# A graph layer on one core: who copies the second range's sums out of PSUM

**Trace summary.** How to read it: one execution, slowest core, us unless ns; L and a number is a source line. 1 busy time by engine, 2 the same in 40 slices (tenths; PEclk the granted TensorE clock), 3 DMA queues, 4 the chain that set the end, 5 groups by cost and what they waited for, 6 DMA issues and landing times.

```text
span 679.9 us, 15525 instructions
## 1 busy us (share of the span) xinstructions
PE 600.1 (88%) x3784; PEld 492.2 (72%) x3784; DVE 640.3 (94%) x2644; ACT 563.6 (83%) x1535; POOL 485.5 (71%) x520
## 2 busy tenths in 40 slices
PE   2001389999999999999999999999999999999997
PEld 2001367888888888888888888888888888888876
DVE  6992769999999999999999999999999999999994
ACT  3103168999999999999999999999999999999995
POOL 7185777777777777777777777777777777777740
PEclk9555599999999999999999999999999999999999
DMA  8013126666665566666566666666666656666552
GB/s 242 10 27 98 37 73 178 158 167 175 179 176 166 158 178 173 179 176 176 164 162 176 175 178 174 162 166 174 178 178 170 168 161 177 177 176 171 158 140 89
DMA packets 89068, 105.41 MB, mean 155 GB/s; under 512 B 13046, under 2 KB 80630, under 8 KB 89050
## 3 DMA queue, kind: packets, MB, share of 16 engines
q1 hardware_dynamic: 72630, 79.11, 37.2%
q0 software_dynamic: 16000, 24.90, 18.3%
q10 hardware_dynamic: 420, 1.21, 0.5%
HBM read 64.35 MB, written 40.81 MB: 155 GB/s over the span
## 4 chain that ended last, share of the span: by engine, by line
DVE 37%; POOL 36%; issue 17%; PE 4%; DMA 3%; ACT 2%; DVEq 0%; SPq 0%; POOLq 0%; ACTq 0%
POOL x_far L516 35%; DVE y L867 11%; DVE hit L748 6%; DVE stats L575 6%; DVE stats L826 3%; DVE key L629 2%; DVE found L624 2%; DVE zT L846 2%; PE ps L1123 1%; DMA x_far<-in_x_dram,src_table 1%; DVE recip L857 1%; ACT h L1035 1%; PE ps L1099 1%; DMA e_src<-in_src_dram 1%; DVE ln L831 1%
## 5 line engine op out<-in xcount | busy, mean ns | idle before, releaser
L516 POOL DMA_INDIRECT x_far<-in_x_dram,src_table x462 | 446.3, 966 | 144.0 <-issue 139.9
L1035 ACT ACTIVATE h<-x_in,ln 128x96 f32<-128x96 f32 x780 | 304.5, 455 | 0.0
L1123 PE MATMUL ps<-Waug,zT 97*128 97x97 f32 x1584 | 213.3, 271 | 0.0
L1123 PEld LDWEIGHTS ps<-Waug,zT 97*128 97x128 f32 x1584 | 209.8, 192 | 2.8 <-DVE zT L846 0.2
L1029 ACT ACTIVATE h<-x_far,ln 128x96 f32<-128x96 f32 x462 | 192.0, 458 | 17.0 <-DVE ln L837 15.4
L748 DVE TENSOR_SCALAR hit<-node,far_n 128x360 f32<-128x360 f32 (+3 forms) x462 | 191.2, 437 | 0.1
L867 DVE SCALAR_TENSOR_TENSOR y<-ps,recip,x_in 128x96 f32<-128x96 f32 x792 | 188.9, 304 | 0.2
L1099 PE MATMUL ps<-ident,h 128*97 128x128 f32 x792 | 143.2, 290 | 7.3 <-ACT h L1035 4.0
L1001 ACT ACTIVATE zT<-ps 97x384 f32<-97x384 f32 x198 | 94.3, 476 | 22.1 <-PE ps L1106 20.2
L575 DVE BATCH_NORM_STATS2 stats<-x_in 128x6 f32<-128x192 f32 x396 | 110.2, 344 | 0.0
L1099 PEld LDWEIGHTS ps<-ident,h 128*97 128x97 f32 x792 | 95.0, 164 | 17.4 <-ACT h L1035 3.6
(11 more groups left out here) (128 smaller groups left out, 321.4 us busy)
## 6 DMA issues: line engine op xcount, KB each, us to landing
x_in<-in_x_dram SPq DMA_DIRECT2D x132, 288.0 KB, 3.3
out_dram<-y SPq DMA_DIRECT2D x132, 288.0 KB
x_far<-in_x_dram,src_table POOLq DMA_INDIRECT x462
packed<-zeros ACTq DMA_DIRECT2D x3, 394.7 KB
e_dst<-in_dst_dram SPq DMA_DIRECT2D x1, 525.0 KB, 4.5
e_src<-in_src_dram SPq DMA_DIRECT2D x1, 525.0 KB, 5.4
packed<-pairs,rank_i POOLq DMA_INDIRECT x12, 3.2
wpairs<-packed,start_i POOLq DMA_INDIRECT x6, 4.5
```

The source lines that it names most:

```text
L516: pool.indirect_dma_start(out=x_far[:, r, t, :], out_offset=None, in_=x, in_offset=bass.IndirectOffsetOnAxis(ap=src_table[:, s, t:t + 1], ...
L1035: done = act.activation(h[:, r, k, 0:D], x_in[:, r, w, t * D:t * D + D], ACT.Relu, bias=L[:, 2, k:k + 1], scale=L[:, 1, k:k + 1])
L1123: last = pe.matmul(ps[:, 4 + w, t * A:(t + 1) * A], zT[:, w, t * P:(t + 1) * P], Waug[:, :], start=True, stop=True)
```

**Old kernel.**

| what | before |
|---|---|
| median of 3 runs | 684.98 us (683.1 to 686.38) |
| the profiled execution's own time | 681.66 us |
| its span | 679.9 us |
| VectorE busy | 640.3 us (94%) |
| TensorE busy | 600.1 us (88%) |
| ScalarE busy | 563.6 us (83%) |
| GpSimd busy | 485.5 us (71%) |
| chain that ended last, share of GpSimd's gathers (L516) | 35% |
| chain that ended last, share of "issue" | 17% |

**Computes.**

```python
def reference(x, src, dst, W, b):
    h = jnp.maximum(_layernorm(x), 0.0)                 # x: [100000, 96]
    messages = h[src] @ W + b                           # 150000 edges
    out = segment_sum(messages, dst, num_segments=N)
    deg = segment_sum(ones, dst, num_segments=N)
    return x + out / clip(deg, 1.0)[:, None]
```

**Modification.** In the steps with ring position 0 and 1 all stays as it is. In the steps with ring position 2 ScalarE copies range 1 as well, behind the h tiles of range 2, and VectorE copies nothing. The counts that TensorE waits for are adapted: per round of three steps ScalarE makes 10 copies and VectorE 2.

```diff
+ACT_COPIES = 10
+DVE_COPIES = 2
 ...
 # VectorE
-                    copy_zT(it, r, first and r == 0)
+                    if r < RING - 1:
+                        copy_zT(it, r, first and r == 0)
 ...
 # ScalarE
-            def copy_zT(s, w, first):
-                if w == DVE_COPY:
+            def copy_zT(s, r, w, first):
+                if w == DVE_COPY and r < RING - 1:
                     return
 ...
                         if w > 0:
-                            copy_zT(s, w - 1, first and r == 0)
+                            copy_zT(s, r, w - 1, first and r == 0)
                         elif r > 0 or not first:
-                            copy_zT(s - 1, GROUP - 1, first and r == 1)
+                            copy_zT(s - 1, (r - 1) % RING, GROUP - 1, first and r == 1)
 ...
 # TensorE
-            def zT_taken(s, w):
-                if w == DVE_COPY:
-                    pe.wait_ge(zT_copied, s + 1)
+            def zT_taken(it, r, w):
+                if w == DVE_COPY and r < RING - 1:
+                    pe.wait_ge(zT_copied, it * DVE_COPIES + r + 1)
                 else:
-                    pe.wait_ge(zT_ready, s * (GROUP - 1) + w + (w < DVE_COPY))
+                    pe.wait_ge(zT_ready, it * ACT_COPIES + r * (GROUP - 1) + w + (w < DVE_COPY or r == RING - 1))
```

More of the change, by code:

```diff
@@ L1038, in body @@
                         if w > 0:
-                            copy_zT(s, w - 1, first and r == 0)
+                            copy_zT(s, r, w - 1, first and r == 0)
                         elif r > 0 or not first:
-                            copy_zT(s - 1, GROUP - 1, first and r == 1)
+                            copy_zT(s - 1, (r - 1) % RING, GROUP - 1, first and r == 1)
             broken = iterations(act, body, lambda: edges_broken(act))
-            copy_zT(STEPS - 1, GROUP - 1, False)
+            copy_zT(STEPS - 1, RING - 1, GROUP - 1, False)
             with act.If(broken != 0):
@@ L1082, in _, with previous, sums @@
             pe.matmul(ps[0:1, 0, 0:2], ones[:, 0:1], flag[:, 0:2], start=True, stop=True).then_inc(faults_summed, 1)
-            def zT_taken(s, w):
-                if w == DVE_COPY:
-                    pe.wait_ge(zT_copied, s + 1)
-                else:
-                    pe.wait_ge(zT_ready, s * (GROUP - 1) + w + (w < DVE_COPY))
-            def sums(s, r, w, first):
+            def zT_taken(it, r, w):
+                if w == DVE_COPY and r < RING - 1:
+                    pe.wait_ge(zT_copied, it * DVE_COPIES + r + 1)
+                else:
+                    pe.wait_ge(zT_ready, it * ACT_COPIES + r * (GROUP - 1) + w + (w < DVE_COPY or r == RING - 1))
+            def previous(it, r):
+                return (it, r - 1) if r > 0 else (it - 1, RING - 1)
+            def sums(it, r, w, first):
+                s = it * RING + r
                 pe.wait_ge(h_ready, s * GROUP + w + 1)
@@ L1095, in sums @@
                 if not first:
-                    zT_taken(s - 1, w)
+                    zT_taken(*previous(it, r), w)
                 for t in range(TILES):
@@ L1114, in sums, with product @@
                               start=False, stop=True).then_inc(z_ready, 1)
-            def product(s, w, first):
-                zT_taken(s, w)
+            def product(it, r, w, first):
+                s = it * RING + r
+                zT_taken(it, r, w)
                 if not first:
@@ L1128, in body @@
                 for r in range(RING):
-                    s = it * RING + r
                     for w in range(GROUP):
-                        sums(s, r, w, first and r == 0)
+                        sums(it, r, w, first and r == 0)
                         if w > 0:
-                            product(s, w - 1, first and r == 0)
+                            product(it, r, w - 1, first and r == 0)
                         elif r > 0 or not first:
-                            product(s - 1, GROUP - 1, first and r == 1)
+                            product(*previous(it, r), GROUP - 1, first and r == 1)
             broken = iterations(pe, body, lambda: edges_broken(pe))
-            product(STEPS - 1, GROUP - 1, False)
+            product(STEPS // RING - 1, RING - 1, GROUP - 1, False)
             with pe.If(broken != 0):
```

**Forecast.** The prediction took GpSimd's gather chain, 585.6 us of the span, to set the pace. Sum: 685.0 + 0 in the loop, + 0.3 in the tail, some tenths back: 685.0 us, between 681.5 and 688.5 us.

**Effect.** Change in run time: +1.8%.

| what | before | after |
|---|---|---|
| median | 683.62 us (6 runs, 682.8 to 686.38) | 696.61 us (6 runs, 694.34 to 698.45) |
| ratio, 95% interval | | 1.0181 (1.0154 to 1.0207) |
| the profiled execution's own time | 681.66 us | 698.45 us |
| its span | 679.9 us | 696.7 us |
| the 462 gathers, busy together | 446.3 us | 461.7 us |

The change costs 13.0 us of the median, or 1.8%. The profiled executions lie 16.8 us apart in their spans.

The account below looks back on a forecast made before the run.

Parts of the forecast that it names:

- GpSimd's gathers are the chain that sets the time, and VectorE only just keeps up: Loop: the gather chain sets the pace; at the end VectorE waits 0.61 us for gathered rows.
- the chain of 585.6 us: GpSimd's 462 gathers, from 70.16 us to the last one's end at 655.72 us, claimed a chain of its own.
- + 0 in the loop: Loop term: next step's h tiles start about when they did, GpSimd's wait for them stays empty; 0 us change.
- VectorE's 12 us buy nothing: Loop: 22 of VectorE's 66 copies go, 0.54 us each, 12 us in all; it then waits for gathered rows instead.
- ScalarE takes the additional copy into its waits: Every third step: ScalarE's waits, 0.20 + 0.28 = 0.48 us, are just the size of its additional copy.
- the tail pays 0.3 us: After the last gather: ScalarE's additional 0.48 us stands before the last range's h tiles; + 0.3 us in the sum.
- The strongest way to the other side: Rival: ScalarE can't fold the copy into its waits; 22 x 0.48 = 10.5 us, 695.5 us; slower by over 0.5%: 0.11.

**Why the prediction was wrong.**

Main cause: the copy's departure shortened VectorE's row of work by 0.46 us in every third step. This shifted its compares, the operations that make the 0/1 matrices, against GpSimd's gathers, so that about one gather in three steps took 1.57 us instead of 0.94 (21 gathers of 1.5 us and more; none before). The 462 gathers, which set the pace, took 461.7 us instead of 446.3, and the span grew from 679.9 to 696.7 us (median 683.62 to 696.61 us). With two useless operations of 0.45 us in the copy's old place the kernel took 683.23 us again.

- *GpSimd's gathers are the chain that sets the time, and VectorE only just keeps up.* This held in part. GpSimd waits for no other engine in the loop, and in six kernels besides before and after, four of them the two kernels with other compares, the span was 232 to 235 us plus the sum of the gathers. But before the change the two rows run locked, 8.88 us a step each: VectorE never stands still in the middle either (busy 100% between 200 and 600 us), and seven undisturbed gathers would need only 7 x 1.248 = 8.74 us.
- *A gather costs 0.966 us with 0.30 us between, so the chain of 585.6 us stays as it is: "+ 0 in the loop".* This step failed: the loop's term was 15.4 us of longer gathers. The mean already held the surplus from meeting compares (0.14 us a step), and the surplus depends on where in a gather the compares begin. The timeline before had gathers of 1.05 and 0.97 us among those of 0.94 at the same places of every step, each over a compare, and the prediction took their mean for a fixed cost. With the compares cut to two columns and statistics in their place the gathers took 437 us in all.
- *VectorE's 12 us buy nothing.* They bought nothing, but the step stopped there, and they brought a loss. Taking 0.46 us out of a row moves all behind it. With the compares cut to two columns and statistics in their place, where the gathers were undisturbed and no longer set the pace, the same move saved 9.3 us (680.37 against 689.71 us).
- *ScalarE takes the additional copy into its waits; the tail pays 0.3 us.* The first half held; the 0.3 us is less than the runs can tell apart. With nobody copying the range at all the kernel took 696.00 us, against 696.61 us with ScalarE's copy, which is within the spread.
- *The strongest way to the other side was ScalarE's row growing by 0.48 us in every third step, 695.5 us.* The time comes within 1.1 us of the measured one, by a mechanism that did not take place. The agreement is chance, and the run without ScalarE's copy shows it.
- The clock plays no part: its mean over the span was 0.943 of full speed in both profiled executions, and the one execution of the changed kernel at 0.998 still took 694.34 us.

What goes with the length of a gather is when the compares begin. In the four kernels whose compares were left whole (before, after, with the useless operations, with nobody copying) the last five compares of a step follow one another closely. All 40 gathers in whose first 0.1 us this row of five began took 1.52 to 1.59 us, and all 129 in which it began 0.60 to 0.65 us after the start took 0.94 to 0.95 us; the second is how the two rows met before the change.

Open: why the first 0.1 us counts so much, and why the row of the changed kernel settles into the pattern with the 1.57 us gather rather than another. Not tried: another order of VectorE's operations that would keep the compares clear of the gathers.

The Trainium skill's rule ("SBUF — State Buffer", "Who interferes with whom") names both forms that held gathers up here, a one-input operation in the two-port mode and one with two SBUF inputs, and leaves out those that did not: the statistics with one SBUF input and the finish with one in PSUM. The runs agree with it in these four, but two inputs in SBUF did not always show. The useless operations put in the copy's old place had both inputs in SBUF too, started 0.15 us into a gather in 17 rounds, and these gathers took 0.94 to 0.95 us. That the compares ran in the two-port mode, and that it is the shared ports, was not measured by itself.

**What to carry to other kernels.**

Where one engine's chain waits for nobody, look at the lengths of its instructions, not only at their mean. Lengths that differ at the same place of every step (0.94, 1.05, 0.97 us) say that another engine is holding it up, and then the price of an edit on that other engine is not its duration but where it pushes the meetings. Before such an edit is judged, put filler of the same length in the old place: that one run separates what the work costs from what its position does. The filler must itself be harmless there, which the lengths of the gathers beside it show.

**What the runs showed of the hardware.**

- GpSimd's gather (indirect DMA, 128 rows) takes 0.944 us undisturbed; beside a run of VectorE compares the longest took 1.58 us in the changed kernel and 1.84 us with the compares of two inputs. The hold-up shows as busy time of the gather and not as a wait: GpSimd's idle time was 144.0 and 145.4 us in two kernels 16.8 us apart.
- It goes both ways. In the kernel before, the compare over 480 columns took 0.64 us where a gather already under way ended some 0.4 us after its start (as at 405.48 us), and about 0.46 us otherwise.
- A gather can be held up over several compares in a row. After the change, the one at 422.65 us ended only during the fourth, though a reciprocal and the shift (a small operation for the normalisation) stand between them.
- Less work can be slower: half the columns in every compare made the kernel before 0.8% slower (689.75 us against 684.16 us in the same series of runs).
